# Ranked linear layer: rows and weights of the base and low-rank products kept as high and low float32r parts, each product as three single passes

## The diff under test

The turned rows are kept as a high part (ScalarE's copy, rounded to float32r) and a low part (what is left, by a VectorE subtraction that reads PSUM again). A and the gate are split by GpSimd at the start. W's high part is copied by ScalarE behind the copy of block 3's rows, and its low part is made by GpSimd in four pieces, between the additions of the bias to blocks 2 to 5. Every product of base and low rank becomes three float32r matmuls. Six loads take over semaphores of earlier loads.

```diff
         def _(pool):
+            k.arrived(pool, "f0_low")
+            link(nc.gpsimd.tensor_copy(ag_parts[:, HI, :, :], ag[:, :, :]))
+            low_part(nc.gpsimd, ag_parts[:, LO, :, :], ag[:, :, :], ag_parts[:, HI, :, :]).then_inc(S["weight_low"], 1)
             k.arrived(pool, "f0_out")
             for b in range(NB):
+                if 2 <= b < 2 + C:
+                    pool.wait_ge(S["parts_high"], 1)
+                    low_part(nc.gpsimd, w_parts[:, LO, b - 2, :], wt[:, b - 2, :], w_parts[:, HI, b - 2, :])\
+                      .then_inc(S["weight_low"], 1)
                 pool.wait_ge(k.xn_ready, NB + b + 1)
                 nc.gpsimd.tensor_tensor(k.x[:, b, :], k.x[:, b, :], bias[:, :], ALU.add).then_inc(S["biased"], 1)
...
             def low_rank(b):
-                pe.wait_ge(k.xt_copied, NB + b + 1)
+                pe.wait_ge(S["xt_low"], b + 1)
...
-                    last = nc.tensor.matmul(ps[:, b % 2, 0:MAXR + NR], xT[:, b, c, :], ag[:, c, :],
-                                            start=c == 0, stop=c == C - 1)
+                    last = split_product(nc, ps[:, b % 2, 0:MAXR + NR], parts(xT, b, c), parts(ag_parts, c),
+                                         c == 0, c == C - 1)
...
-                if b >= 2:
-                    pe.wait_ge(k.xt_copied, NB + b - 1)
+                after_first(pe, S["xt_low"], b - 1)
                 k.transpose4(6 + b % 2, k.xn[:, b % 2, :]).then_inc(k.xt_ready, 1)
                 if b == 0:
-                    k.arrived(pe, "f0_low")
+                    pe.wait_ge(S["weight_low"], 1)
...
-            k.arrived(pe, "f0_w")
+            pe.wait_ge(S["weight_low"], 1 + C)
...
-                        nc.tensor.matmul(ps[:, 2 + i % 4, :], xT[:, i, c, :], wt[:, c, :], start=c == 0, stop=False)
+                        split_product(nc, ps[:, 2 + i % 4, :], parts(xT, i, c), parts(w_parts, c), c == 0, False)
...
-                nc.scalar.copy(xT[:, b, :, :].rearrange("p c t -> p (c t)"), ps[:, 6 + b % 2, :])\
+                nc.scalar.copy(xT[:, HI, b, :, :].rearrange("p c t -> p (c t)"), ps[:, 6 + b % 2, :])\
                   .then_inc(k.xt_copied, 1)
+                if b == 3:
+                    k.arrived(act, "f0_w")
+                    nc.scalar.copy(w_parts[:, HI, :, :], wt[:, :, :]).then_inc(S["parts_high"], 1)
...
+            def x_low(b):
+                dve.wait_ge(k.xt_copied, NB + b + 1)
+                low_part(nc.vector, xT[:, LO, b, :, :].rearrange("p c t -> p (c t)"), ps[:, 6 + b % 2, :],
+                         xT[:, HI, b, :, :].rearrange("p c t -> p (c t)")).then_inc(S["xt_low"], 1)
+
             for b in range(NB):
                 if b >= 2:
                     dve.wait_ge(k.xt_ready, NB + b - 1)
                 k.normed(dve, 1, b, k.xn[:, b % 2, :]).then_inc(k.xn_ready, 1)
+                if b >= 1:
+                    x_low(b - 1)
+            x_low(NB - 1)
```

More of the change, by code:

```diff
@@ L28 @@
 SHARED = {"f1_gw": "x0", "f1_small": "x1", "f1_b2": "x2", "f2_bias": "x3", "a2_table": "ctxT0_0", "a2_ahead": "ctxT1",
-          "a2_ctx": "a0_w1", "f2_w": "a0_w0_0", "a3_consts": "a0_v", "f3_consts": "a0_w2"}
+          "a2_ctx": "a0_w1", "f2_w": "a0_w0_0", "a3_consts": "a0_v", "f3_consts": "a0_w2", "f0_low": "x0", "f0_w": "x1", "f0_out": "x2",
+          "a1_tables": "x3", "a1_wv": "a0_w0_1", "a1_mask": "ctxT0_1"}
 def after_first(eng, sem, value):
@@ L607, in ranked_lora @@
         wt = k.sb(ctx, "f0_w", [P, C, D])
+        w_parts = k.sb(ctx, "f0_w_parts", [P, 2, C, D], F32R)
         ag = k.sb(ctx, "f0_ag", [P, C, MAXR + NR])
+        ag_parts = k.sb(ctx, "f0_ag_parts", [P, 2, C, MAXR + NR], F32R)
         bt = k.sb(ctx, "f0_bt", [MAXR, D])
@@ L611, in ranked_lora @@
         gate_b = k.sb(ctx, "f0_gate_b", [P, NR])
-        xT = k.sb(ctx, "f0_xT", [P, NB, C, P])
+        xT = k.sb(ctx, "f0_xT", [P, 2, NB, C, P], F32R)
         low = k.sb(ctx, "f0_low", [P, NB, MAXR + NR])
@@ L627, in ranked_lora @@
         S = {n: k.sem("f0_" + n) for n in (
-            "onehot_ready", "rope_high", "rope_low", "table_ready", "table_copied",
+            "onehot_ready", "parts_high", "weight_low", "xt_low", "rope_low", "table_ready", "table_copied",
             "low_ready", "low_copied", "biased", "gated", "gt_ready",
@@ L647, in _ @@
             link = Link(pool, k.pool_own, k.pool_count)
+            k.arrived(pool, "f0_low")
+            link(nc.gpsimd.tensor_copy(ag_parts[:, HI, :, :], ag[:, :, :]))
+            low_part(nc.gpsimd, ag_parts[:, LO, :, :], ag[:, :, :], ag_parts[:, HI, :, :]).then_inc(S["weight_low"], 1)
             k.arrived(pool, "f0_out")
             for b in range(NB):
+                if 2 <= b < 2 + C:
+                    pool.wait_ge(S["parts_high"], 1)
+                    low_part(nc.gpsimd, w_parts[:, LO, b - 2, :], wt[:, b - 2, :], w_parts[:, HI, b - 2, :])\
+                      .then_inc(S["weight_low"], 1)
                 pool.wait_ge(k.xn_ready, NB + b + 1)
                 nc.gpsimd.tensor_tensor(k.x[:, b, :], k.x[:, b, :], bias[:, :], ALU.add).then_inc(S["biased"], 1)
-            pool.wait_ge(S["rope_high"], 1)
+            pool.wait_ge(S["parts_high"], 2)
             low_part(nc.gpsimd, rope_parts[:, LO, :, :], rope[:, :, :], rope_parts[:, HI, :, :])\
@@ L727, in _ @@
             k.arrived(act, "a1_tables")
-            nc.scalar.copy(rope_parts[:, HI, :, :], rope[:, :, :]).then_inc(S["rope_high"], 1)
+            nc.scalar.copy(rope_parts[:, HI, :, :], rope[:, :, :]).then_inc(S["parts_high"], 1)
             for b in range(NB):
```

## What the kernel has to compute

```python
def _L0_ffn_ref(hidden_states, W, b, A, B, gate_w, gate_b):
    RANKS = (8, 16, 32, 64)
    out = jnp.einsum('bsd,od->bso', hidden_states, W) + b
    x = hidden_states.reshape(-1, d_in)
    scores = x @ gate_w.T + gate_b
    probs = softmax(scores)            # top 1 of 4; its weight, divided by itself, is 1
    lora_outputs = stack([x @ A[:r, :].T @ B[:, :r].T for r in RANKS], axis=1)
    sel = take_along_axis(lora_outputs, selected[:, :, None], axis=1)
    return out + sum(sel * routing_weights[:, :, None], axis=1)

x = x + _L0_ffn_ref(_layernorm(x), L0_ffn_W, L0_ffn_b, L0_ffn_A, L0_ffn_B, L0_ffn_gate_w, L0_ffn_gate_b)
```

## Baseline

| what | value |
| --- | --- |
| median of three runs | 1313.1 us (1312.69 to 1319.38) |
| the profiled execution | 1313.76 us, its span 1311.2 us |
| busy share of the span | PE 91%, PEld 65%, DVE 68%, POOL 38%, ACT 32% |
| mean granted TensorE clock | 0.961 of full |
| first phase of this layer on PE | 162.4 to 177.9 us |
| second phase on PE | 177.7 to 215.7 us |
| granted clock, 162 to 168 us | 0.50 |
| granted clock, 168 to 178 us | 0.85 |
| granted clock, 178 to 222 us | 1.00 |
| ScalarE copy of 128x512 from PSUM | 0.59 us |

### Profiler output for the unedited kernel

How to read it: one execution, slowest core, us unless ns; L and a number is a source line. 1 busy time by engine, 2 the same in 40 slices (tenths; PEclk the granted TensorE clock), 3 DMA queues, 4 the chain that set the end, 5 groups by cost and what they waited for, 6 DMA issues and landing times. The chain is left out here.

```text
span 1311.2 us, 17438 instructions
## 1 busy us (share of the span) xinstructions
PE 1189.1 (91%) x5814; PEld 855.7 (65%) x5814; DVE 894.4 (68%) x1561; ACT 420.3 (32%) x1129; POOL 495.8 (38%) x476
## 2 busy tenths in 40 slices
PE   5978699899999999999999999867999989988986
PEld 4855464677777777777778777644788655544553
DVE  5556853877777767777767777644654669858996
ACT  4342121122322333223233233325332145511554
POOL 3085443644344343444444443212120203354552
PEclk9988889899999999999999999988999989989998
DMA  6000240110111101011110100014100030000001
GB/s 234 1 1 1 71 179 8 57 32 25 38 29 32 32 24 38 26 32 28 36 32 24 32 26 7 1 35 160 65 1 0 20 105 1 1 0 1 1 1 64
DMA packets 22713, 49.23 MB, mean 38 GB/s; under 512 B 4290, under 2 KB 5315, under 8 KB 21251
## 3 DMA queue, kind: packets, MB, share of 16 engines
q1 hardware_dynamic: 22658, 48.53, 11.3%
HBM read 46.42 MB, written 2.10 MB: 37 GB/s over the span
## 5 line engine op out<-in xcount | busy, mean ns | idle before, releaser
L911 POOL TENSOR_TENSOR a_qT<-a_turned 128x512 f32<-128x512 f32 x64 | 81.5, 1274 | 271.8 <-DVE a_turned L1131 271.8
L1070 ACT ACTIVATE a_prob<-ps,a_bias 128x128 f32<-128x128 f32 x256 | 90.6, 366 | 175.2 <-DVE a_bias L1160 175.2
L44 PE MATMUL ps<-a_xT,a_wq 128*128 128x512 f32 x288 | 126.3, 439 | 2.6 <-issue 2.6
L44 PE MATMUL ps<-a_wo,a_oT 128*128 (+1 forms) x256 | 112.7, 440 | 10.7 <-DVE a_oT L56 10.7
L1153 DVE COPY_PREDICATED ps<-a_hidden,a_fill 128x512 f32<-128x512 int32 x64 | 72.2, 1128 | 66.3 <-issue 65.7
L45 PE MATMUL ps<-a_xT,a_wq 128*128 128x512 f32 x288 | 115.3, 400 | 0.0
L46 PE MATMUL ps<-a_xT,a_wq 128*128 128x512 f32 x288 | 115.0, 399 | 0.0
L46 PE MATMUL ps<-a_wo,a_oT 128*128 (+1 forms) x256 | 102.2, 399 | 0.0
L127 POOL TENSOR_SCALAR varpe<-meanvar 128x1 f32<-128x1 f32 x64 | 30.5, 477 | 186.8 <-DVE meanvar L122 186.8
L45 PE MATMUL ps<-a_wo,a_oT 128*128 (+1 forms) x256 | 101.2, 395 | 0.0
L1011 PEld LDWEIGHTS ps<-a_kT,a_qT 128*128 128x128 f32 x512 | 66.1, 192 | 41.7 <-issue 38.8
(11 more groups left out here) (322 smaller groups left out, 2856.5 us busy)
## 6 DMA issues: line engine op xcount, KB each, us to landing
a_piece<-in_a_wq SPq DMA_DIRECT2D x32, 256.0 KB, 2.6
a_piece<-in_a_wo SPq DMA_DIRECT2D x32, 256.0 KB, 3.0
f_whole<-in_f_w SPq DMA_DIRECT2D x6, 1024.0 KB, 6.1
ctxT<-in_ctxT SPq DMA_DIRECT2D x3, 1024.0 KB, 7.5
x<-in_x SPq DMA_DIRECT2D x8, 256.0 KB, 8.4
f_w<-in_f_w SPq DMA_DIRECT2D x2, 1024.0 KB, 6.6
a_wk<-in_a_wk SPq DMA_DIRECT2D x8, 256.0 KB, 2.6
a_wv<-in_a_wv SPq DMA_DIRECT2D x1, 2048.0 KB, 11.8
```

The lines of the kernel that those rows point to most:

```text
L44: nc.tensor.matmul(out, weights[HI], moving[HI], start=first, stop=False)
L911: nc.gpsimd.tensor_tensor(dst, turned[:, slot, 0, :], turned[:, slot, 1, :], ALU.add)\
L1070: nc.scalar.activation(prob[:, slot, h, :], ps[:, S_BANK, h * P:(h + 1) * P], ACT.Exp, bias=bias[:, slot, h:h + 1], scale=scale, accum_out ...
```

## Expected

TensorE was taken to bound the layer, with the next following directly. Terms: 7 us later at the gate, 4.3 us back from base products, about 3 us slower, so 1316 us; range 1310 to 1321 us.

## On the chip

Slower: a run takes 0.66% more time than it did.

The change makes the kernel slower: a median of 1321.24 us (12 executions, 1318.71 to 1325.76) against 1312.89 us (12 executions, 1308.51 to 1319.38), a ratio of 1.0066 with a 95% interval of 1.0049 to 1.0083. The profiled execution took 1325.76 us, the slowest of the twelve, its span 1323.7 us.

A forecast was written before the change was run, and what follows sets the result against it.

The forecast's parts named there:

- the list of parts: Gain from base products; losses from low-rank products, GpSimd's split of A and the gate, and ScalarE's copy of W.
- The step that failed: First phase: low-rank products going from 8 to 12 matmuls add 0.5 us a block at full clock, 0.8 at half.
- the sum: Whole kernel: 7 us later at the gate, 4.3 us back from base products, about 3 us slower.
- The first phase was said to end near 185 us: First phase ends near 185 instead of 177.9 us, and VectorE's gate near 191.6 instead of 184.6.
- GpSimd's split of A and the gate: Start of the first phase: 272 columns twice cost about 1.5 us and hold the transposes.
- ScalarE's copy of W: First phase: four times 512 columns, some 2 us, stall block 4 by up to 1 us.
- The gain of the split base product: Second phase: 0.7 us less a block, counted for six of eight blocks, about 4.3 us.
- GpSimd's low parts of W: Interleaved with bias additions, they are done near 183.5 us and just miss the path.
- The way named to no slowdown: First phase: 68-column float32r passes take half the float32 time; gate near 186.5, kernel about 1311 us if W's low parts come early.
- The 0.12 us of the forecast: First phase: pace of each 68-column low-rank matmul at full clock, 0.2 us at half, taken to be the weight load.

The follow-up runs named there:

- the first pair of traces: Profiled executions of the kernel before and of the change, layer 53.2 and 65.5 us; both were traced again unchanged, the kernels taking 1310.54 and 1319.31 us.

## Afterwards

### Why the prediction was wrong in its time

The forecast was 1316 us, about 3 us slower, from 1310 to 1321; the kernel took 1321.24, 8.35 us slower. The direction and the list of parts were right, and the term that decides the time was mis-sized by what it took for granted.

- The step that failed: that twelve narrow low-rank passes in place of eight would cost 0.5 us a block at full clock and 0.8 at half, about 4.5 us in all. The prices of a pass were right, 0.11 us at full clock and 0.21 at half, but the sum let the clock rise in the first phase as in the kernel before, where it went from 0.50 to 1.00 some 6 us after the second transposes. With the change it stayed at 0.50 for all eight blocks, and this is the main cause of the slowdown: from the second transposes to the first base product 25.8 us in place of 12.9. About 7 of these 13 us are the extra passes, all at the half-clock price; about 6 are the transposes and passes of about five blocks that had run at full clock before, which the sum put at nothing. Two things met: the phase begins at 0.50, after 4.4 us without a matmul, and float32r passes of 68 columns did not raise it.
- The runs that show it: with the low-rank product alone put back to plain float32 the kernel took 1313.93 us; with the float32r passes kept but made 272 columns wide, so that the low-rank values are not the reference's, 1314.11; with two products of 512 columns put into the wait before the passes, so that the clock was up for the first five blocks, 1314.83; with the base product put back to plain float32 and the narrow passes kept, 1324.68. So the narrow passes at half clock account for about 7 of the 8.35 us.
- TensorE was shown busy for 25.81 of 26 us at 0.50. The Trainium skill, "TensorE: Matmul & The Clock Gate", section "What's actually happening", says that the clock gate has two levels, 1.2 and 2.4 GHz, and that a monitor sets it by how busy the engine has been recently. The two levels are what these traces show; an engine that looks busy in the trace was not enough here.
- The first phase was said to end near 185 us and the gate (the choice of rank, computed by VectorE) near 191.6: they came at 194.0 and 199.2, in a trace that began the layer 1.5 us later. The base products of blocks 0 and 1 began at half clock too, and ended after the gate (202.3 us).
- GpSimd's split of A and the gate, said to cost 1.5 us: 1.85 in the first pair of traces and 1.4 in the second. Right.
- ScalarE's copy of W, said to stall block 4 by up to 1 us: it took 1.90 us and stalled nothing, as the slow passes left TensorE no idle time in that stretch.
- The gain of the split base product, said to be 4.3 us over six blocks: 3.85 in the trace, and 3.4 between the medians with and without it. Right in kind, a little large.
- GpSimd's low parts of W were said to just miss the path. They did in the change, done at 187.5 us for base products that began at 194.0; where the clock rose they did not: with the plain low-rank product the base products began at 183.6 us, as the last low part ended.
- The way named to no slowdown (float32r passes of 68 columns at half the price of float32 ones) is not what the traces show: both start 0.11 us apart at full clock and 0.21 at half. The 0.12 us of the forecast shares out the last pass's tail among the eight (1.01 us for eight).

### What to carry to other kernels

Before a product with few moving columns is turned into more, cheaper passes, price it at both clocks, and ask whether the new stream still lifts the clock where the old one did: with narrow float32r passes, each with its own weight load, TensorE here looked full in the trace and ran at half clock throughout. Read the granted clock by stretch beside the busy share, in the kernel before to see where a rise is being counted on, and after it first of all. Splitting a wide product and leaving a narrow one whole are separate choices: here the wide one gained 3.4 us and the narrow one lost more than twice that.

### What the runs showed of the hardware that was not expected

- A rise of the clock was not kept by a TensorE shown busy. With 3.6 us of 512-column work put ahead of the narrow passes the clock rose near 166 us and fell near 176.5 amid passes of 68 columns; with passes of 272 columns it stayed at 1.00 from 172 to 214 us, even over 2.0 us without a matmul near 191. With plain float32 products of 68 columns it was 1.00 until near 184 and fell right after shorter pauses, 0.41 and 1.20 us without a matmul. Each of these is one trace.
- The pace of narrow passes that each load their own weights follows the clock: 0.11 us at full clock and 0.21 at half, for 68 columns; passes of 272 columns took 0.12 and 0.23, so four times the columns cost next to nothing.
- VectorE's operations on 8 elements of each row took 0.17 us when GpSimd was idle and over 1 us beside a GpSimd operation of 1.3 to 2.4 us. Timeline with the change (GpSimd idle there), and with the low-rank product alone put back to plain float32:

```profile
194.81 0.17 DVE L774 COPY f_before<-f_scores 128x8 f32<-128x8 f32 x1
```

```profile
183.52 3.74 POOL L661 TENSOR_TENSOR x<-x,f_bias 128x512 f32<-128x512 f32 x3
183.65 1.18 DVE L774 COPY f_before<-f_scores 128x8 f32<-128x8 f32 x1
184.87 1.20 DVE L775 COPY f_after<-f_scores 128x8 f32<-128x8 f32 x1
```

The gate, from the scores to its last part, so took 8.4 us with the plain low-rank product (182.78 to 191.19) against 4.7 with the change (194.58 to 199.23), so that a first phase whose last matmul came 9.7 us earlier (20.2 us after the first transposes, not 29.9) gained less than that at the end. The Trainium skill, "SBUF — State Buffer", section "Who interferes with whom", says that the port pair that VectorE and GpSimd share is an exclusive lock: where both need it, the first has it for its whole instruction and the other waits. The trace agrees: each of these VectorE operations ends about when a GpSimd operation does (184.83 and 186.07 us, where the three GpSimd ones take 1.25 us each from 183.52).
